# The second image held in one tile: its transforms moved to the lead's end, its scale chain into the steps

## The chip, the cores and the metric

One Trainium2 chip, all 8 cores, one program on each. The batch of 16 images is shared out, two to a core, and the cores don't talk to each other. The metric is the device time of one execution in microseconds (us), that of the slowest core.

## What is computed

`x` is 16 x 96 x 128 x 128 in float32. It goes through a group normalisation (32 groups of 3 channels), then a convolution in three branches of 32 channels, a full 3x3 convolution of the 96 channels, and `x` is added:

```python
xn = group_norm(x)                      # 32 groups
x_0, x_05, x_1 = xn[:, :32], xn[:, 32:64], xn[:, 64:]
x_0  = conv3x3(x_0, conv0_w * gate(mean(x_0)))
alpha = 0.1 + 0.8 * sigmoid(mlp(mean(x_05)))
Fre  = frft2d(x_05, alpha)              # two 128x128 complex matrices, left and right
Mix  = conv1x1(concat(real, imag), conv05_w * gate)
x_05 = abs(frft2d(Mix, -alpha)) / (H * W)
x_1  = irfft2(conv1x1(rfft2(x_1), conv1_w * gate(mean(x_1))))
out  = conv3x3(concat(x_0, x_05, x_1), conv2_w) + conv2_b + x
```

The fractional Fourier transforms need alpha, and alpha needs the statistics of channels 30 to 65 (the groups that channels 32 to 63 lie in). The gates and the scales of the normalisation need those of all 96.

## The kernel before, in words

Each core runs a program written out by hand for every engine: queues on TensorE (`pe`), ScalarE (`act`), VectorE (`dve`), GpSimd (`pool`) and SyncE (`sp`, which issues nearly all transfers), tied by semaphores. There is no scheduler: the order within a queue is the order of the code, and a wait holds up all that stands behind it in that queue.

The parts, in order of time, for image 0 and image 1 of a core:

- **Start.** Image 0 is loaded whole into the tile `first`, 96 channels in 16 cuts of 6. VectorE takes statistics of channel pairs, first those of channels 30 to 65, makes alpha and from it the matrix of the turn (`ghi`, `glo`).
- **Lead.** `LEAD_STEPS` = 17 steps (`lead(i)`). Each does one pair of channels of image 0's middle branch: `turn_in_rows` (L832 to L834), ScalarE's copy `keep_rows` (L1200), VectorE's `low_rows` (L1800), `turn_in_columns` (L856 to L858), ScalarE's copy `keep_turned` (L1210). A value is split into a high and a low part (`xhi`, `xlo`, `thi`, `tlo`). Beside it each lead step does a pair of the third branch (`transposes` L874, `conjugates` L885), five pairs ahead of the turn, and so goes over to image 1 (j >= 16) in step 11. The results are stored to planes in DRAM. The remaining statistics and image 0's scale chain (means, variances, square root, two layers, sigmoid, mixing weights, scaled weights, kept weights) are threaded through the steps, one part a step on each engine.
- **Second weights.** The weights of the last convolution `w2raw` are the last of nine `set_loads`. ScalarE scales them in six parts in lead steps 0 to 5 (L1105, `second_weights`), GpSimd adds them up into `u2`.
- **Between.** `CONJ_BETWEEN` = 2 steps (t = -2, -1).
- **Steps.** 64 steps (t), 32 per image, each four rows of output of the first stage: `first_conv_and_mixes` (L904, L913, L924) reads the planes and flipped strips (`flip_strips`, L1914) that SyncE loads two steps ahead; ScalarE and GpSimd make squares, sums (L1399) and roots (L1246); VectorE makes the `windows` (L1774 to L1792) into `tb`; TensorE makes the products of the last convolution from them (L949), 48 matmuls in a step, in each fourth step 72, from t = 5 on. VectorE folds the results (`fold_half`), GpSimd sums (`combine`, L1347) and issues the transfer that adds `x` in flight (`add_residual`, L1360), and SyncE stores.
- **Image 1's own lead** runs within image 0's steps: one pair of the turn a step in t = 2 to 17, conjugates until t = 8. It uses one bank for rows and one for columns, where image 0's has two of each.
- **Image 1's chain before.** VectorE reads all of image 1 once more in 24 pieces of 512 columns (`piece`, L1543, twelve loads of 512 KB) in lead steps 5 to 12 and runs one scale chain for everything, alpha too, from half step -14 on (`beside`). Pairs for the turn and the conjugates are loaded a second time (`load_pair`, `load_conj`, 128 KB each).
- **Tail.** The last products, the edge products (L965), the last jobs' `combine`, `add_residual` and stores; `finish_edge` on VectorE (L1957, L1962) for the last four rows.

Lines that the steps below touch:

```python
BEFORE = 5
CONJ_BETWEEN = 2
PAIR_AT = 2
UNITS_AT = (0, 2, 4, 6, 9, 11, 13, 15, 18)   # product units by step of a batch of 8
...
                if part == 0:
                    act.wait_ge(setup_in, 16 * len(set_loads))
```

Of the kernel before, what the change touches and what calls it, by code (L numbers as in the profile page):

```python
# [9 lines left out]
ALU = mybir.AluOpType  # L10
ACT = mybir.ActivationFunctionType

N = 128
# [10 lines left out]
PIECE = 512  # L24
THIRDS = C * HW // N // (8 * PIECE)
PIECES = 8 * THIRDS
# [9 lines left out]
CUTS = C // CUT  # L36

# [9 lines left out]
assert S == G and S % GROUP == 0 and THIRDS == 3 and C * HW == N * PIECES * PIECE  # L47
# [8 lines left out]
CONJ_BETWEEN = 2  # L56
STATISTICS_A_STEP, FIRST_SUMS = 6, 3
SUMS_FROM, PIECES_A_STEP = 5, 3
STAT_BUFFERS = 6
RAW_BUFFERS = 4  # L60
# [3 lines left out]
FIRST_FLIP = -2  # L64
THIRDS_AT, MEANS, VARIANCES, ROOTS, SCALES = -14, -12, -10, -10, -6
LAYERS, LOGITS, SIGMOIDS, TURNS, SINES = -5, -5, -5, -5, -5
TABLE, MATRIX, PLANES0, PLANES1, MIXING, SUMS = -5, -4, 0, 0, -2, 2
KEEP = 24
PAIR_AT = 2
CONJ_AT = -(BEFORE + LEAD_STEPS + CONJ_BETWEEN - PAIRS)  # L70
# [37 lines left out]
def constants():  # L108
# [23 lines left out]
    for k, src in enumerate((0, G, 2 * G)):  # L132
        sel[src + n % G, k, n] = 1
    quarter = (3 * n[:, None] + np.arange(3)) // 4
    c = np.arange(C)
    same_group = n[:, None] // 4 == c // 3
    means = np.zeros((N, N + 4 * C))
    means[:, 0:N] = (n[:, None] // 4 == n // 4) / 12
    means[:, N:N + C] = same_group / 12
    means[:, N + C:] = (quarter[:, :, None] == c).reshape(N, 3 * C) / 4  # L140
# [7 lines left out]
            "c_means": means.astype(f32), "c_own": own.astype(f32), "c_sgn": sgn.astype(f32),  # L148
# [3 lines left out]
def build(nc, x, out, cs):  # L152
# [5 lines left out]
    x_stat = x.rearrange("n c h w -> n (c h w)").rearrange("n (p f) -> n p f", p=N)  # L158

    x_img = x[:, G:C].rearrange("n (t c) h w -> n t h c w", t=2)  # L160
# [9 lines left out]
    with ExitStack() as ctx:  # L170
# [18 lines left out]
        tb_flat = sb("tb", [N, 2 * TAPS * BATCH * (N + 2)])  # L189
        tb = tb_flat[0:C, :].rearrange("p (a b c d) -> p a b c d", a=2, b=TAPS, c=BATCH)  # L190

        turn_planes = [sb(f"turn_planes{i}", [N, 2, 4, N]) for i in range(2)]
        stats = sb("stats", [N, PIECES, 6])
        mv = sb("mv", [N, THIRDS, 2])
        w_mix = sb("w_mix", [N, 4, 2 * G])
        sel, means = sb("sel", [C, 3, N]), sb("means", [N, N + 4 * C])
# [7 lines left out]
        gm, chm, dev, ssq = sb("gm", [N, 1]), sb("chm", [C, 2]), sb("dev", [N, 3]), sb("ssq", [N, 3])  # L204
        sd, t96, gap = sb("sd", [C, 1]), sb("t96", [C, 2]), sb("gap", [C, 1])
        hid, hidb, hidw = sb("hid", [NH, 1]), sb("hidb", [NH, len(BLOCKS)]), sb("hidw", [NH, 5 * G])
        mean3 = sb("mean3", [N, 1])
# [22 lines left out]
        prow = sb("prow", [2, 2, 3, N])  # L230
        pimg = sb("pimg", [N, 4, N])

        arena = sb("arena", [N, 19208 + (RAW_BUFFERS - 2) * 2 * N + (CONJ_BUFFERS - 2) * 4 * N])
        at = [0]

        def carve_from(tile, *dims):
# [1845 lines left out]
```

## Time and profile before

| | us |
|---|---|
| median of 2 runs | 465.92 (465.72 to 466.13) |
| the profiled execution | 465.94 |
| span of its slowest core (7) | 464.2 |
| spans of the eight cores | 457.3 to 464.2 |
| mean granted clock of TensorE, core by core | 0.961 to 0.970 |

A span runs from a core's first to its last instruction; the profiled execution's time has 1.7 us around it. Busy time of an engine counts its working instructions, not its waits. Line numbers (L904) are those of the kernel before. All rows are from core 7.

### The profile page before, as it was taken

Reading aid. Unit: us, or ns where it says so; the run is one execution under the profiler, and the core shown is the slowest. Engines: PE = TensorE matmul, PEld = TensorE weight load, DVE = VectorE, ACT = ScalarE, POOL = GpSimd, SP = SyncE. Lnnn points to the kernel's source line nnn. Section 1 sums busy time; section 2 is a strip of 40 time slices with the busy share of each in tenths; the row PEclk is TensorE's granted clock in tenths of the full one; section 3 lists DMA queues with packets and bytes.
Section 4 is the critical chain, followed back from the end, with each engine's and each line's share of the span. In section 5 each row is a group of like instructions: output and inputs, shape, how many; then the busy total and the mean of one; then the engine's idle time right before and its main releaser. Section 6 shows DMA issues by size and latency. Waiting matters only on the chain.

```text
span 464.2 us, 15507 instructions; the slowest of 8 cores (457.3 to 464.2 us)
## 1 busy us (share of the span) xinstructions
PE 403.4 (87%) x5974; PEld 298.2 (64%) x5974; DVE 357.0 (77%) x1029; ACT 283.6 (61%) x612; POOL 160.1 (35%) x184
## 2 busy tenths in 40 slices
PE   0567996957889999999998998999999999899990
PEld 0456996944666776677666765566666666566780
DVE  3765799637999788888687987788879889798842
ACT  1325774664677556675677776768677677577310
POOL 1101234101432234344344435335255444345451
PEclk9997997987999999999999999999999999999996
DMA  7998999486898777987889899998997998987576
GB/s 197 229 232 249 226 263 306 136 222 152 192 216 196 177 195 164 228 186 191 190 208 217 229 221 195 237 224 196 250 250 180 239 230 193 228 198 192 133 151 145
DMA packets 88382, 95.87 MB, mean 207 GB/s; under 512 B 9384, under 2 KB 72694, under 8 KB 88310
## 3 DMA queue, kind: packets, MB, share of 16 engines
q1 hardware_dynamic: 84326, 82.50, 69.5%
q0 software_dynamic: 3984, 12.39, 15.7%
q8 instruction: 48, 0.79, 0.8%
q14 instruction: 24, 0.20, 0.2%
HBM read 69.04 MB, written 25.82 MB: 204 GB/s over the span
## 4 chain that ended last, share of the span: by engine, by line
PE 58%; DMA 12%; SPq 11%; DVE 7%; issue 5%; ACT 3%; POOL 1%; POOLq 0%; DVEq 0%; ACTq 0%
PE bank L949 24%; PE bank L904 12%; DMA arena<-planes 10%; SPq L518 4%; PE bank L856 4%; PE bank L858 3%; PE bank L857 3%; PE bank L885 2%; PE bank L832 2%; PE bank L833 1%; PE bank L834 1%; POOL arena L1399 1%; SPq L564 1%; SPq L590 1%; DMA tb<-in_w 1%
## 5 line engine op out<-in xcount | busy, mean ns | idle before, releaser
L949 PE MATMUL bank<-tb,u 96*32 96x256 f32 x3456 | 199.0, 378 | 0.0
L949 PEld LDWEIGHTS bank<-tb,u 96*32 96x32 f32 x3456 | 129.3, 109 | 55.4 <-issue 0.7
L904 PE MATMUL bank<-arena,cur_w 128*32 128x256 f32 x768 | 96.4, 383 | 13.4 <-DVE arena L1915 10.1
L1399 POOL TENSOR_TENSOR arena<-arena 128x256 f32<-128x256 f32 x64 | 52.1, 815 | 158.0 <-ACT arena L1191 118.1
L904 PEld LDWEIGHTS bank<-arena,cur_w 128*32 128x32 f32 x768 | 49.8, 110 | 46.4 <-issue 12.0
L1191 ACT ACTIVATE arena<-bank 128x512 f32<-128x512 f32 x64 | 38.2, 597 | 60.6 <-PE bank L913 60.4
L913 PE MATMUL bank<-arena,cur_freq 101*32 101x256 f32 x512 | 67.8, 385 | 0.0
L1387 POOL TENSOR_TENSOR xlo<-arena,xhi 128x256 fp32r<-128x256 f32 x32 | 24.4, 762 | 116.5 <-ACT xhi L1110 53.7
L1237 ACT ACTIVATE dr<-bank,cur_bf 64x256 f32<-64x256 f32 x128 | 60.2, 471 | 1.8 <-PE bank L927 0.4
L1246 ACT ACTIVATE dr<-arena 32x256 f32<-32x256 f32 x128 | 52.9, 413 | 8.8 <-POOL arena L1399 5.0
L1774 DVE SCALAR_TENSOR_TENSOR arena<-dr 96x256 f32<-96x256 f32 x65 | 34.0, 523 | 28.7 <-ACT dr L1246 28.0
L1360 POOL DMA_DIRECT2D arena<-in_x x51 | 44.2, 1056 | 8.4 <-POOL arena L1399 4.8
L1784 DVE TENSOR_TENSOR arena<-dr 96x384 f32<-96x384 f32 (+1 forms) x65 | 43.0, 661 | 0.0
L1200 ACT ACTIVATE thi<-bank 128x512 fp32r<-128x512 f32 x32 | 19.1, 597 | 35.3 <-PE bank L834 35.2
L1800 DVE TENSOR_TENSOR tlo<-bank,thi 128x512 fp32r<-128x512 f32 x32 | 22.1, 690 | 22.8 <-ACT thi L1200 22.6
L924 PE MATMUL bank<-arena,cur_fft 128*32 128x256 f32 x256 | 39.3, 383 | 0.0
L856 PE MATMUL bank<-ghi,thi 128*128 128x256 f32 x128 | 38.8, 303 | 0.2 <-DVE tlo L1800 0.2
L1182 ACT ACTIVATE arena<-arena,cur_rb 128x256 f32<-128x256 f32 x60 | 36.1, 602 | 1.5
L857 PE MATMUL bank<-glo,thi 128*128 128x256 f32 x128 | 36.8, 287 | 0.0
L858 PE MATMUL bank<-ghi,tlo 128*128 128x256 f32 x128 | 36.8, 287 | 0.0
L1347 POOL TENSOR_TENSOR arena<-arena 128x512 f32<-128x512 f32 x24 | 32.7, 1361 | 10.1 <-DVE arena L1744 8.5
L1914 DVE COPY arena<-arena 64x1016 f32<-64x1016 f32 x32 | 23.7, 741 | 14.3 <-DMA arena<-planes 13.5
(201 smaller groups left out, 714.7 us busy)
## 6 DMA issues: line engine op xcount, KB each, us to landing
arena<-in_x POOLq DMA_DIRECT2D x24, 384.0 KB, 6.6
out<-arena SPq DMA_DIRECT2D x24, 384.0 KB, 4.0
planes<-turn_planes SPq DMA_DIRECT2D x32, 256.0 KB, 4.1
arena<-in_x SPq DMA_DIRECT2D x32, 256.0 KB, 5.3
arena<-planes SPq DMA_DIRECT2D x32, 256.0 KB
arena<-in_x SPq DMA_DIRECT2D x124, 64.0 KB, 4.5
arena<-in_x SPq DMA_DIRECT2D x62, 128.0 KB, 4.5
arena<-planes SPq DMA_DIRECT2D x62, 128.0 KB, 5.2
```

The lines of the kernel that those rows point to most:

```text
L856: mm(y, thi[b][:, cut], high, start=(part == 0), stop=False)
L857: mm(y, thi[b][:, cut], low_part, start=False, stop=False)
L858: last = mm(y, tlo[b][:, cut], high, start=False, stop=(part == 1))
L904: last = mm(ps_c0[2 * odd * G:(2 * odd + 1) * G, 0:2 * N], cur_w0[n % 2][:, dw, odd, :], here[:, :, dw:dw + N], start=(dw == 0), stop=(dw ...
L913: last = mm(ps_mix[(1 + 2 * odd) * G:(2 + 2 * odd) * G, part * 2 * N:(part + 1) * 2 * N], cur_freq[n % 2][0:C + NP, part * G:(part + 1) * ...
L924: last = mm(ps_c0[(1 + 2 * odd) * G:(2 + 2 * odd) * G, 0:2 * N], cur_fft[n % 2][:, :], mixed(1, odd), start=True, stop=(s > 0 or odd == 1))
L949: last = mm(bank[j * G:(j + 1) * G, w * 2 * N:(w + 1) * 2 * N], u2[:, m, dw, third * G:(third + 1) * G], tb[:, g % 2, m, 2 * quarter:2 * q ...
L1237: op = act.activation(dr[0:2 * G, k * ROWS + odd:(k + 1) * ROWS:2, :], strip(ps_c0[both, 0:2 * N]), ACT.Identity, bias=cur_bf[n % 2][both, ...
L1246: op = act.activation(dr[2 * G:3 * G, k * ROWS + odd:(k + 1) * ROWS:2, :], strip(sq[(1 + 2 * odd) * G:(2 + 2 * odd) * G, 0, :]), ACT.Sqrt)
L1360: pool.dma_start(flat(tile), rows, accum_op=ALU.add).then_inc(res_in[slot], 16)
L1399: pool.tensor_tensor(sq[:, 0, :], sq[:, 0, :], sq[:, 1, :], ALU.add).then_inc(sum_sb, 1)
L1784: tt(dif[0:C, a:z], span(was + 1 + a, z - a), span(was - 1 + a, z - a), ALU.subtract)\
```

## The change

Channels 30 to 95 of image 1 are loaded once, in 11 cuts of 6 channels (384 KB each), one per lead step, into a tile of their own, `held`; statistics, turn and conjugates all read it there. Channels 0 to 29 follow in five cuts into the same tile's free part in steps 0, 3, 6, 9 and 12. Image 1's chain is split as image 0's is: alpha from channels 30 to 65 in lead steps 4 to 16 (`second_turn`), the scales and weights from all channels in steps 2 to 26 (`later`). The pieces, `means` and their buffers go. Four steps stand between lead and steps (`BETWEEN` = 4), and the turn of image 1 runs in t = -3 to 12 (`PAIR_AT` = -3), its conjugates until t = 6. `w2raw` is loaded in lead step 2 under a semaphore of its own and used by ScalarE in lead steps 5 to 10. Image 0's sums of constants and what follows move one or two lead steps back. `tb` holds five slots of two windows instead of two of eight, with a wait for the reader at every second step. In the tail the residual of the last job is loaded ahead into `xlast` and VectorE adds it (`fold_last`) instead of GpSimd's sum and adding transfer; the edge goes the same way.

```diff
-CONJ_BETWEEN = 2
-SUMS_FROM, PIECES_A_STEP = 5, 3
+BETWEEN = 4
+HELD_FROM, TURN_SUMS = 4, 9
+WEIGHTS_FROM, WEIGHTS_LOAD = 5, 2
-PAIR_AT = 2
+LATER_FROM, LATER_SUMS = 2, 17
+PAIR_AT = -3
...
+            def load_held(cut):
+                channel = G - 2 + cut * CUT if cut < HELD // CUT else cut * CUT - HELD
+                at_ = held_at(channel)
+                sp.dma_start(held[:, at_:at_ + CUT, :], x[1, channel:channel + CUT].rearrange("c h w -> h c w"))\
+                  .then_inc(held_in[cut], 16)
...                                                   # SyncE, steps
+                if t % 3 == 0 and t // 3 < CUTS - HELD // CUT:
+                    sp.wait_ge(xs_sb, PAIRS + t + 2)
+                    sp.wait_ge(bn_sb, C // 2 + (G + 4) // 2)
+                    load_held(HELD // CUT + t // 3)
...                                                   # SyncE, lead
+                if i < HELD // CUT:
+                    load_held(i)
+                if i == WEIGHTS_LOAD:
+                    sp.dma_start(w2raw[0:C], cs["w2"]).then_inc(w2_in, 16)
...                                                   # TensorE
+            def second_turn(i):
+                if i == TURN_SUMS + 1:
+                    turn_means(1)
+                if i == TURN_SUMS + 2:
+                    turn_variances(1)
+                if i == TURN_SUMS + 4:
+                    turn_logit(1)
+                if i == TURN_SUMS + 7:
+                    make_g(1)
+                    make_rows(1)
...                                                   # VectorE, lead
+            def second_turn(i):
+                turn_pairs, conj_pairs = range(G - 2, 2 * G + 2, 2), range(2 * G + 2, C, 2)
+                at_ = 3 * (i - HELD_FROM)
+                for channel in (*turn_pairs, *conj_pairs)[max(at_, 0):max(at_, 0) + 3] if at_ >= 0 else ():
+                    statistics(1, channel)
+                if i == TURN_SUMS:
+                    turn_sums(1)
+                if i == TURN_SUMS + 2:
+                    deviations_a(1)
+                if i == TURN_SUMS + 3:
+                    plus_epsilon_a(1)
+                if i == TURN_SUMS + 4:
+                    hidden_a(1)
+                if i == TURN_SUMS + 6:
+                    turns_of(1)
+                if i == TURN_SUMS + 7:
+                    scaled_vectors(1)
+                    table(1)
...                                                   # VectorE, steps, ahead of windows(t)
+            def later(t):
+                if 0 <= t - LATER_FROM < (G - 2) // 2:
+                    statistics(1, 2 * (t - LATER_FROM))
+                if t == LATER_SUMS:
+                    sums(1)
+                if t == LATER_SUMS + 1:
+                    deviations(1)
+                if t == LATER_SUMS + 2:
+                    plus_epsilon(1)
+                if t == LATER_SUMS + 3:
+                    scales(1)
+                if t == LATER_SUMS + 4:
+                    hidden_weighted(1)
+                if t == LATER_SUMS + 5:
+                    logits(1)
+                if t == LATER_SUMS + 6:
+                    mixing_weights(1)
+                    fft_weights(1)
+                if t == LATER_SUMS + 7:
+                    scaled_weights(1)
+                if t == LATER_SUMS + 8:
+                    keep_weights(1)
...                                                   # VectorE, between
-            for t in range(-CONJ_BETWEEN, 0):
+            for t in range(-BETWEEN, 0):
+                if t == PAIR_AT - 1:
+                    copy_g(1)
+                    plane_rows(1)
+                if t == PAIR_AT:
+                    planes(1, 0)
+                    planes(1, 1)
                 if pair_at(t) is not None:
                     low_rows(1, pair_at(t))
                 if pair_at(t + 1) is not None:
                     high_pair(1, pair_at(t + 1))
+            flip_strips(0)
...                                                   # VectorE, tail
+            def fold_last(job, res):
+                dve.wait_ge(half_sb, half_done(job, 1))
+                mids = rows_of(mid2[middle][p, tiles], 0)
+                tt(rows_of(res[p], 0), rows_of(res[p], 0), mids, ALU.add)
+                stt(rows_of(res[p], 2), mids, 4.0, rows_of(res[p], 2), ALU.mult, ALU.add).then_inc(last_sb, 1)
+                dve.wait_ge(c2_ps, done(3 * job + 2))
+                tt(out4[slot][p, 0, tiles], one, out4[slot][p, 2, tiles], ALU.add)
+                tt(out4[slot][p, 3, tiles], two, out4[slot][p, 1, tiles], ALU.add).then_inc(half_sb, 1)
...
+                tt(ost[slot][p, tiles], ost[slot][p, tiles], res[p], ALU.add).then_inc(px_sb, 1)
```

## Rows read from the trace of the kernel before

**Rows 1.** The page: busy time of each engine, share of the span, instructions.

```profile
PE 403.4 (87%) x5974; PEld 298.2 (64%) x5974; DVE 357.0 (77%) x1029; ACT 283.6 (61%) x612; POOL 160.1 (35%) x184
```

**Rows 2.** Stretches: length, busy us of each engine (instructions), clock, DMA share, GB/s.

```profile
100.00:107.30 7.30, 5.05 (x26) 3.45 (x26) 2.50 (x11) 4.51 (x12) 0.00 (x0) 0.53 0.55 158
...
150.00:250.00 100.00, 99.58 (x1508) 69.08 (x1511) 79.53 (x206) 66.49 (x142) 38.05 (x44) 1.00 0.81 194
250.00:430.90 180.90, 170.28 (x3090) 119.02 (x3086) 151.89 (x448) 130.55 (x284) 78.10 (x87) 1.00 0.93 216
```

**Rows 3.** Timeline of ScalarE in the lead: start, length, instruction, idle before it.

```profile
36.06 0.92 ACT L1105 ACTIVATE tb<-tb 96x864 f32<-96x864 f32 x1 [6.74 <-DMA tb<-in_w]
...
57.82 1.28 ACT L1125 ACT_TABLE_LOAD   x1
59.12 0.20 ACT L1125 ACTIVATE sd<-sd 96x1 f32<-96x1 f32 x1
```

**Rows 4.** Timeline of TensorE in the lead: lead steps 1, 5, 10, 14, its end.

```profile
29.05 0.36 PE L832 MATMUL bank<-ghi,xhi 128*128 128x256 f32 x1
...
51.77 0.36 PE L832 MATMUL bank<-ghi,xhi 128*128 128x256 f32 x1
...
68.05 0.36 PE L832 MATMUL bank<-ghi,xhi 128*128 128x256 f32 x1
...
87.02 0.37 PE L832 MATMUL bank<-ghi,xhi 128*128 128x256 f32 x1
...
87.83 0.28 PE L856 MATMUL bank<-ghi,thi 128*128 128x256 f32 x1
...
89.27 0.60 PE L885 MATMUL bank<-mats,arena 128*128 128x128 f32 x4
...
102.12 1.23 PE L885 MATMUL bank<-mats,arena 128*128 128x128 f32 x4 [3.91 <-ACT arena L1219]
```

**Rows 5.** Timeline of TensorE: steps 0, 5, 6, 11, 12, 13, 23, 62.

```profile
107.33 0.41 PE L904 MATMUL bank<-arena,cur_w 128*32 128x256 f32 x2 [0.16 <-issue]
...
134.24 0.41 PE L904 MATMUL bank<-arena,cur_w 128*32 128x256 f32 x2
...
141.30 0.38 PE L904 MATMUL bank<-arena,cur_w 128*32 128x256 f32 x1
...
176.22 0.38 PE L904 MATMUL bank<-arena,cur_w 128*32 128x256 f32 x1
...
182.58 0.38 PE L904 MATMUL bank<-arena,cur_w 128*32 128x256 f32 x1
...
190.24 0.38 PE L904 MATMUL bank<-arena,cur_w 128*32 128x256 f32 x1
...
246.69 0.41 PE L904 MATMUL bank<-arena,cur_w 128*32 128x256 f32 x2
...
425.86 0.41 PE L904 MATMUL bank<-arena,cur_w 128*32 128x256 f32 x2 [0.38 <-ACT arena L1178]
```

**Rows 6.** Timeline of VectorE: mixing weights of image 0 and of image 1.

```profile
71.40 0.83 DVE L1627 TENSOR_TENSOR new_freq<-gates 32x32 f32<-32x32 f32 x1
...
109.52 0.40 DVE L1620 SCALAR_TENSOR_TENSOR gates<-gates,w_mix 128x256 f32<-128x256 f32 x1
...
112.19 0.21 DVE L1643 TENSOR_SCALAR bmir<-cols,cst 128x1 f32<-128x1 f32 x1
```

**Rows 7.** Groups by line: count, busy us and mean ns, idle before them.

```profile
L1465 DVE BATCH_NORM_STATS2 tb<-arena 128x6 f32<-128x256 f32 x48 | 17.3, 418 | 4.6 <-DMA arena<-in_x 4.6
L1543 DVE BATCH_NORM_STATS2 stats<-tb 128x6 f32<-128x512 f32 x24 | 15.0, 679 | 0.0
```

**Rows 8.** Timeline of GpSimd: the last job's adding transfer is issued.

```profile
452.37 1.62 POOL L1360 DMA_DIRECT2D arena<-in_x  x2 [0.30 <-POOL arena L1347]
```

**Rows 9.** Timeline of SyncE's queue: the edge store, its last.

```profile
460.45 0.88 SPq L724 DMA_DIRECT2D out<-arena  x1
```

**Rows 10.** Timeline of VectorE: its last operation.

```profile
454.73 0.69 DVE L1962 TENSOR_TENSOR arena<-arena 96x512 f32<-96x512 f32 x1
```

More of the change, by code:

```diff
@@ L253, in build @@
         at[0] = 0
-        raw_f = [carve(2, N) for _ in range(2)]
-        raw_h = [carve(2, N) for _ in range(RAW_BUFFERS)]
         x0raw = [carve(4, N) for _ in range(2)]
@@ L280, in build @@
         sig_a = carve_from(tb_flat, 1)
-        at[0] = tb_flat.shape[1] // 2
-        stat_raw = [carve_from(tb_flat, 2 * PIECE) for _ in range(STAT_BUFFERS)]
+        at[0] = (G + 4) * N
+        sums_m = (first_sums, sums_of(held.rearrange("p a b -> p (a b)")))
+        dev_a, sq_a, ssq_a = (tile[:, 0:12, :] for tile in first_sums[2:5])
         table_load = sb("table_load", [1, 1])
@@ L1438, in _ @@
             pool.wait_ge(credited, 1)
-            for t in range(-CONJ_BETWEEN, 0):
+            for t in range(-BETWEEN, 0):
                 if pair_at(t + 1) is not None:
@@ L1943, in step @@
                 full, at_ = divmod(t, BATCH)
-                wide = done(3 * job_of(0, full - 2, 2) + 2) if at_ == 0 and full >= 2 else None
-                windows(t, k, tb[0:C, full % 2, :, at_, 1:N + 1], top=(s == 1), bottom=(s == 0), wide=wide)
+                quarter = at_ // 2
+                reader = JOBS * full + (quarter - 1 - JOBS if quarter else -JOBS - 1)
+                wide = done(3 * reader + 2) if at_ % 2 == 0 and reader >= 0 else None
+                windows(t, k, tb[0:C, quarter_slot(full, quarter), :, at_ % 2, 1:N + 1],
+                        top=(s == 1), bottom=(s == 0), wide=wide)
@@ L1946, in step @@
                 if e == BATCH - 1 and batch >= 1:
                     fold_half(*image_batch(batch - 1), 2, 1)
-                beside(2 * t + 1)
-            def finish_edge():
-                job = job_of(NS, 0, 0)
-                slot, p = job % OUT_BUFFERS, slice(0, C)
+            def fold_last(job, res):
+                slot, middle = job % OUT_BUFFERS, job % 2
+                bank = ps_c2[half_bank(job, 2)]
+                p, tiles = (slice(0, C), slice(0, 1)) if job == EDGE_JOB else (slice(0, N), slice(0, 2))
+                one, two = (bank[p, w * 2 * N:(w + 1) * 2 * N].rearrange("p (a b) -> p a b", a=2)[:, tiles]
+                            for w in range(2))
+                dve.wait_ge(half_sb, half_done(job, 1))
[5 more added lines that the diff above has]
+                tt(out4[slot][p, 3, tiles], two, out4[slot][p, 1, tiles], ALU.add).then_inc(half_sb, 1)
```

487 lines of the change are left out of this document (190 added, 297 removed).

## Prediction

> **What bounds the kernel now.** I read the page's busy times first: TensorE is busy for 403.4 of the slowest core's 464.2 us, VectorE for 357.0 [rows 1]. Averages hide stages, so next comes a table of stretches. Where first-image or second-image convolution steps run, TensorE is the limit: 99.6 of 100 us busy between 150 and 250, with VectorE at 79.5, and 170.3 of 180.9 after 250, with the DMA engines at 0.93 [rows 2]. Between 100 and 107.3 TensorE is busy only 5.05 us and its granted clock is 0.53, that is mostly the lower level of 1.2 GHz [rows 2]. So there are three places where this change can win or lose: the lead (27 to 107 us), the 64 steps, and the tail. The timelines of single engines give each boundary: I take the first matmul of L832 as the start of a lead step and of L904 as that of a step.
>
> The profiled execution took 465.94 us, its span is 464.2, so 1.7 lie around it; the median of the runs is 465.92, the same. The sum is made against 465.94.
>
> **1. The ScalarE wait in lead step 0.** ScalarE's first part of the second convolution's weights waits for all nine set loads, of which the weights come last; it sat idle 6.74 us until they landed [rows 3], and the conjugate copies behind it held TensorE, so that lead step 1 starts at 29.05 and lead step 5 only at 51.77 [rows 4]: 22.7 us. The change loads these weights in lead step 2 under their own semaphore and uses them from lead step 5; the 256 KB of `means` is gone too. Without the wait a lead step is rows 0.81, columns 1.44 [rows 4], conjugates and transposes some 0.8, plus the small plane products: about 3.6 each, 14.4 for four. VectorE keeps up (16 statistics by 0.36, five low-row subtractions by 0.6, small copies: 11.8 us). Lead step 5 starts at about 43.4: 8.4 earlier. Bounds: 6 (the wait alone) to 9. On SP's queue the weights' load now stands behind three 384 KB loads and ahead of the conjugates' stores; ScalarE wants it some 8 us after its issue, and if it were late, ScalarE would wait again, at most the 6.7 of before.
>
> **2. Lead steps 5 to 9.** VectorE loses three 0.6 us pieces a step and gains three statistics: 24 pieces cost 15.0 us in all, 48 statistics 17.3 [rows 7], 33 of the new 48 in the lead. These steps are held by TensorE and by ScalarE's table loads, which stay: before, 51.77 to 68.05 [rows 4]; I give them the same 16.3. Credit for the lighter VectorE: 0 here, and 0 to 3 in the range. The statistics' loads are issued four lead steps (12 us) ahead and land in about 7, so VectorE's new waits on them cost nothing; if one is late, the low rows behind it and TensorE's columns wait with it.
>
> **3. Lead steps 10 to 16.** Before: 68.05 to 102.12, 34.1 us [rows 4], with a wait for the mixing weights and at the end 3.9 idle while the second image's whole scale chain (three table loads) finishes. After, the wait for constant sums moves one step back, but the second image's turn chain is threaded through the same steps: sums at VectorE's lead step 9, means on TensorE at 10, variances 11, root 12, logit 13, sigmoid 14, sine 15, matrix 16. Each is waited for within its own step, behind other work. My walk, engine by engine with the durations above: TensorE waits about 4 at lead step 10 (turn sums stand behind the mixing weights on VectorE), 3.5 at 13 (root, then 1.0 us of kept weights, statistics and hidden layer ahead of the logit), a table load each in 12, 14 and 15. Lengths 7.8, 6.1, 2.9, 7.5, 4.2, 3.7, 3.7: 35.9, 1.8 more than before. So the gain at the end of the lead is 8.3 - 1.8 = 6.5. Bounds for the 1.8: -5 (VectorE has slack everywhere) to +7 (each of the seven meetings costs a further 0.7).
>
> A table load takes 1.28 us and the next instruction starts 0.02 after it [rows 3]; the change has two more of them. The Trainium skill's page ScalarE: Activation LUTs (What ACT_TABLE_LOAD costs) adds about 1.38 us of drain to each switch; by that the two extra ones would cost 2.8 us more and the sum would come to 459.0. The row shows no such gap, so it is left out.
>
> **4. Between lead and step 0.** Two steps become four, and the last three carry pairs of the second image. Before: 102.12 to 107.33, 5.2 us [rows 4, 5]. After: copy of the matrix and plane rows (2.7) and the first split give about 3.6 before the first rows product; then rows 0.81, ScalarE's copy 0.60, VectorE's low rows 0.69 stand one behind the other, since the second image has one bank for rows, and each further pair adds columns 1.44 and a conjugate, 4.1 a pair. 3.6 + 2.2 + 2 x 4.1 + the flip of strips that now stands behind the last low rows (1.2) = 15.2. Cost: 10.0, bounds 7 to 15.
>
> **5. Steps 0 to 4.** Before 26.9 us, 5.38 a step [rows 5], held by VectorE (mixing weights of the second image, planes), a late planes transfer and the first pairs. After: the mixing and the SP waits for pair loads are gone, but every step has a pair, two conjugate copies, and a root table load in step 0. I take 5.3 a step: 0.4 gained; bounds -4 to +5.
> Step 5 then starts at 134.24 - 6.5 + 10.0 - 0.4 = 137.3.
>
> **6. Steps 5 to 22.** TensorE is the limit, so work that leaves them shortens them. Before, pairs ran until step 17: steps 5 to 22 took 246.69 - 134.24 = 112.45. A step costs 7.06 with pair and conjugates (134.24 to 141.30), 6.36 with a pair (176.22 to 182.58), 7.66 with a pair and a third product (182.58 to 190.24), and 4.59 on average with neither (39 steps from 246.69 to 425.86) [rows 5]. After: 5, 6 at 7.06; 7, 9, 10, 11 at 6.36; 8, 12 at 7.66; step 13 with columns alone some 5.6; 14 to 22 at 4.59: 14.1 + 25.4 + 15.3 + 5.6 + 41.3 = 101.7, 10.7 less. The 15 remaining statistics (0.36 each, steps 2 to 16) fit VectorE's free fifth [rows 2]. SP's new waits before the late loads (`xs_sb`, `bn_sb`) are met two steps earlier; behind them stand stores and the next strips, so a miss would stall step t+2; I cost it at nothing. The finer windows' slots wait for a product that ended at least two steps before: nothing.
>
> **7. The second image's scale chain in steps 17 to 25.** It adds about 8 us of VectorE, and its mixing weights (VectorE 109.52 to 112.4, 2.9 us; up to 4.9 in the lead, where single operations took 0.83 instead of 0.17 [rows 6]) come in step 23 ahead of that step's windows, while TensorE waits for them at its end. The windows of the step before, fold halves and a flip stand ahead of it, so that VectorE gets there about 3.7 us (my estimate) into a step of 3.9: TensorE waits 3.7 + 2.9 - 3.9 = 2.7, and 0.3 elsewhere: +3.0, bounds 0 to 9. What is late next are windows 23, with two steps to spare. From there to step 63 nothing changes: 0.
>
> **8. The tail.** Before, the last job goes GpSimd sum, accumulating transfer from 452.37 [rows 8], landing at about 460.4, and only then do its store and the edge store (issued 460.45 [rows 9], end 464.2) go. VectorE's own last operation ends at 455.4 [rows 10]. After, the residual is in SBUF and VectorE adds it: last operation at about 455.2, edge store right behind it, then the same 3.75: 459.0. Gain 5.2; bounds 2 (the job before still uses such a transfer, issued one job earlier, and three stores queue) to 6. SP's wait ahead of the early load is on step 61, long past.
>
> Sum: -6.5 + 10.0 - 0.4 - 10.7 + 3.0 - 5.2 = -9.8, rounded to **456.2 us** (ratio 0.979). About 2% is what a measurement of this kernel can tell from no change, and 456.6 is that line.
>
> **Rivals.**
> A, **slower**: the pairs outside their cover run at the lower clock. TensorE was granted 0.53 after an idle of 3.9 [rows 2, 4]; the new between stage idles a quarter of the time and the lead has two idles of about 4. The stretch of 7.3 us at 0.53 cost about 3.4. One or two such are in my sum, as in the trace of before; from three more on the gain is gone, and five more give 473. For it: idles of 3.7 and more. Against: leads of 2.8 us with short gaps keep full clock. The Trainium skill's TensorE: Matmul & The Clock Gate (The HAM clock gate) says that the clock is throttled by default and that activity releases it. Chance 0.08, 467 to 475.
> B, **the burst costs more**: the chain in steps 17 to 25 meets GpSimd and a table change, 5 more: 461. VectorE's 84% in these steps speaks for it. 0.17.
> C, **the lead uses the lighter VectorE and the 4.5 MB fewer transfers**: 4 off lead steps 10 to 16 and 3 off the between stage: 449. Against: the chain's meetings. 0.26.
> D, **the tail is hidden anyway**: the second-last job's accumulating transfer ends last; only 2 of 5.2 come: 459.4. 0.07. That the loads aren't held at all is excluded by the diff.
> The forecast itself, 453 to 459.5, has 0.42, of which 0.24 lies below 456.6. So faster by over 2%: 0.24 + 0.26 = 0.50; within: 0.18 + 0.17 + 0.07 = 0.42; slower: 0.08. Range 447 to 464: it leaves out A and the ends of C.
>
> **What the profile after would show.** Term 1: no idle at ScalarE's first weight part, lead step 5 before 45. Term 3: TensorE waits for VectorE's turn sums and hidden layer near lead steps 10 and 13. Term 4: 13 to 17 us between the lead's last step and step 0. Term 6: steps of 4.6 from step 14. Term 7: one TensorE wait of 2 to 4 us before constant sums in step 23. Term 8: no GpSimd transfer for the last job, end within 4 us of VectorE's last operation. The prediction is wrong if terms 3 to 5 add more than 10, or if the steps without pairs don't fall to 4.6 because transfers or VectorE hold them.

## The result, and the profile after

Prediction 456.2 us (447 to 464); measured 485.23 (median of 11 runs, 483.7 to 514.4) against 467.86 for the kernel before on the same chip (10 runs). The ratio is 1.038, interval 1.031 to 1.046: slower, where faster was forecast. In every execution of that measurement at least one pair of cores ran a long stretch at a granted clock of 0.81; in three later measurements few executions do, and there the changed kernel is 0.5 to 0.7% slower than the kernel before: 1.006 (1.002 to 1.009), 1.007 (1.003 to 1.011), 1.005 (1.002 to 1.008). So there are two things to explain: the first measurement's 485 us where the later ones have 470, which is a matter of clock, and the 4 us by which the changed kernel is slower in all of them, where 10 fewer were forecast. (The record has no number for the chip of the first measurement. It is called the first chip here and the others the second to fifth, but it may be one of these at another hour.)

The cores of the changed kernel's profiled execution (484.57 us), span and mean granted clock:

```profile
core 1: 480.1 us, clock 0.910
core 2: 482.8 us, clock 0.907
...
core 4: 461.4 us, clock 0.967
core 5: 465.4 us, clock 0.960
```

Cores 0 to 3, 6 and 7 are alike, 4 and 5 are the pair that escaped. Stretches of core 1 (length, busy us of each engine with its instructions, clock, DMA share, GB/s), columns as in [rows 2]:

```profile
94.00:95.40 1.40, 1.28 (x11) 1.07 (x9) 0.58 (x4) 1.39 (x4) 0.32 (x2) 1.00 0.91 165
95.60:100.00 4.40, 3.27 (x26) 2.31 (x26) 2.65 (x10) 3.17 (x9) 0.00 (x0) 0.81 0.75 215
...
150.00:250.00 100.00, 100.00 (x1294) 62.91 (x1290) 77.91 (x208) 59.29 (x124) 31.68 (x35) 0.81 0.64 163
250.00:255.00 5.00, 5.00 (x82) 2.72 (x77) 4.09 (x15) 3.72 (x9) 1.38 (x2) 0.81 0.98 242
256.00:270.00 14.00, 14.00 (x244) 8.54 (x240) 12.73 (x45) 9.47 (x21) 4.46 (x5) 1.00 0.63 137
```

and of core 4:

```profile
95.60:100.00 4.40, 3.14 (x26) 2.03 (x25) 2.93 (x9) 2.22 (x7) 0.72 (x1) 0.99 0.69 188
...
100.00:107.00 7.00, 6.01 (x30) 5.61 (x29) 1.41 (x4) 1.15 (x3) 0.73 (x1) 0.52 0.48 147
107.00:150.00 43.00, 34.14 (x322) 27.41 (x321) 27.42 (x67) 25.68 (x52) 11.12 (x13) 0.92 0.63 169
150.00:250.00 100.00, 98.93 (x1566) 65.80 (x1567) 91.77 (x256) 68.33 (x144) 38.99 (x41) 1.00 0.75 192
250.00:427.40 177.40, 167.10 (x3008) 116.17 (x3004) 150.87 (x456) 129.39 (x279) 74.84 (x84) 0.99 0.90 217
```

Both cores show TensorE as good as full between 150 and 250, but core 1 gets 1294 matmuls done and core 4 gets 1566: a busy share says nothing of the clock. The level is neither of the two of [rows 2]. On core 1 it comes between 95.4 and 95.6 us and goes between 255 and 256, while TensorE stays as busy as before; over the six cores it comes at 94.8 to 95.7 and goes at 255.2 to 255.8. Over all 14 executions whose cores are on record, cores with it have a mean span of 482.9 us (64 cores), the others 464.6 (48 cores).

Everything that concerns the kernel itself is therefore read from cores without it. Timeline of TensorE of core 4, the rows that answer to [rows 4, 5] (start, length, instruction, idle ahead of it): lead step 5, the second turn's means, the matrix, the first three pairs of the second image, steps 0, 2, 5, 23, constant sums, step 62.

```profile
42.54 0.36 PE L810 MATMUL bank<-ghi,xhi 128*128 128x256 f32 x1
...
67.14 0.63 PE L733 MATMUL bank<-tb,ones 128*128 128x48 f32 x2 [4.10 <-DVE tb L1470]
...
95.33 0.60 PE L951 MATMUL bank<-el,mats 128*128 128x256 f32 x2
...
100.29 0.56 PE L810 MATMUL bank<-ghi,xhi 128*128 128x256 f32 x1
...
111.03 0.36 PE L810 MATMUL bank<-ghi,xhi 128*128 128x256 f32 x1
...
115.24 0.41 PE L882 MATMUL bank<-arena,cur_w 128*32 128x256 f32 x2 [3.03 <-DVE arena L1876]
...
127.03 0.46 PE L882 MATMUL bank<-arena,cur_w 128*32 128x256 f32 x2 [2.48 <-DVE arena L1876]
...
145.75 0.41 PE L882 MATMUL bank<-arena,cur_w 128*32 128x256 f32 x2
...
248.38 0.39 PE L882 MATMUL bank<-arena,cur_w 128*32 128x256 f32 x2
...
255.74 0.22 PE L789 MATMUL bank<-new_freq,bsel 96*5 96x64 f32 x1 [3.28 <-DVE bmir L1597]
...
429.42 0.41 PE L882 MATMUL bank<-arena,cur_w 128*32 128x256 f32 x2 [0.38 <-ACT arena L1158]
```

Lead steps 1 to 5 and steps 5 to 22 came nearly as forecast. What did not: step 0 waits 3.03 us and step 2 2.48 for L1876, the reversal of the strips on VectorE (step 4 waits 2.15 for it too). VectorE's own timeline around step 0 shows why it is late:

```profile
112.66 0.69 DVE L1754 TENSOR_TENSOR tlo<-bank,thi 128x512 fp32r<-128x512 f32 x1 [3.38 <-ACT thi L1180]
...
113.58 0.69 DVE L1875 COPY arena<-arena 64x1016 f32<-64x1016 f32 x1
114.19 0.70 DVE L1876 COPY arena<-arena 64x8 f32<-64x8 f32 x1
...
120.53 0.69 DVE L1754 TENSOR_TENSOR tlo<-bank,thi 128x512 fp32r<-128x512 f32 x1 [5.64 <-ACT thi L1180]
```

It stood 3.4 us waiting for the rows of the last pair between, and the reversal was queued behind. In step 0 the same wait is 5.6 us. VectorE is idle in these waits; what stands behind them in its queue is late with it.

The tail, VectorE's last operations and SyncE's last stores, answers to [rows 8 to 10]: GpSimd has no transfer after 450 us.

```profile
453.96 1.22 DVE L1929 TENSOR_TENSOR arena<-arena 128x1024 f32<-128x1024 f32 x1
...
457.86 0.69 DVE L1929 TENSOR_TENSOR arena<-arena 96x512 f32<-96x512 f32 x1
```

```profile
454.87 2.70 SPq L608 DMA_DIRECT2D out<-arena  x3
458.58 0.32 SPq L717 DMA_DIRECT2D out<-arena  x1
```

**Where the time is.** One core is no good ruler here, since the spans of equal cores differ by 7 us. This table gives, for each kernel, stage lengths from the first matmul of each step's first convolution (L904 before, L882 after), averaged over the cores without 0.81 of its profiled executions; "changed" is three executions on three chips.

```
us, mean of cores      step 0 at  0-4   5-22   23-31  32-61  tail  span
before                   106.3   26.3  112.5   41.4  136.4  37.2  460.1
changed (24 cores)       115.6   31.1  103.1   45.7  136.4  32.1  464.0
 difference               +9.3   +4.8   -9.4   +4.3    0.0  -5.1   +3.9
 forecast                 +3.5   -0.4  -10.7   +3.0    0.0  -5.2   -9.8
before + w2 load         104.6   27.5  112.5   41.2  136.0  37.3  459.0
before + new end         105.8   26.1  112.5   41.0  136.7  32.1  454.2
before + both (16)       105.3   26.5  112.5   41.3  136.7  32.1  454.3
changed, w2 back (16)    119.7   31.5  103.5   46.1  137.0  32.2  470.0
changed, 2 between       107.3   30.8  109.0   46.0  136.2  32.0  461.2
changed, flip early      113.0   29.5  103.7   45.6  136.3  32.0  460.1
changed, sums later (6)  114.5   31.6  103.2   44.0  136.9  32.0  462.3
2 between + sums later   106.3   30.7  109.0   44.1  136.6  32.0  458.8
flip early + sums later  112.7   29.7  103.6   44.3  136.6  32.0  458.9
changed, hole in step 3  125.4   31.2  103.3   46.6  137.7  32.0  476.3
```

8 cores where nothing is said. Below, "mean core span" is the mean over all cores without 0.81 in all executions of a kernel (standard error 0.3 to 0.6 us): 460.2 to 461.5 for the kernel before on four chips, 464.4, 464.4 and 464.8 for the changed one. The table is from one or two executions of a kernel, so its spans stray from these means by up to 1 to 2 us.

### The profile page after: what moved, and what is told of

Read it like the earlier page. It is cut to its first block and busy times, and to the rows that moved or that the text cites. A ratio compares the mean times of both kernels' runs of the same rounds, so it can differ in the third digit from the quotient of the medians.

```text
span 482.8 us, 15545 instructions; the slowest of 8 cores (461.4 to 482.8 us)
## 1 busy us (share of the span) xinstructions
PE 429.2 (89%) x5972; PEld 312.3 (65%) x5972; DVE 360.3 (75%) x1064; ACT 288.2 (60%) x620; POOL 155.7 (32%) x181
## 5 line engine op out<-in xcount | busy, mean ns | idle before, releaser
L927 PE MATMUL bank<-tb,u 96*32 96x256 f32 x3456 | 209.5, 394 | 0.0
L927 PEld LDWEIGHTS bank<-tb,u 96*32 96x32 f32 x3456 | 132.4, 113 | 63.2 <-issue 0.4
L882 PE MATMUL bank<-arena,cur_w 128*32 128x256 f32 x768 | 102.5, 402 | 13.8 <-DVE arena L1876 10.0
L882 PEld LDWEIGHTS bank<-arena,cur_w 128*32 128x32 f32 x768 | 50.7, 114 | 48.8 <-issue 11.4
L891 PE MATMUL bank<-arena,cur_freq 101*32 101x256 f32 x512 | 71.7, 403 | 0.0
L1754 DVE TENSOR_TENSOR tlo<-bank,thi 128x512 fp32r<-128x512 f32 x32 | 22.0, 687 | 51.2 <-ACT thi L1180 49.2
L1728 DVE SCALAR_TENSOR_TENSOR arena<-dr 96x256 f32<-96x256 f32 x65 | 32.9, 506 | 32.1 <-ACT dr L1226 30.7
L834 PE MATMUL bank<-ghi,thi 128*128 128x256 f32 x128 | 42.0, 328 | 2.3 <-DVE tlo L1754 2.3
L902 PE MATMUL bank<-arena,cur_fft 128*32 128x256 f32 x256 | 41.7, 405 | 0.0
L835 PE MATMUL bank<-glo,thi 128*128 128x256 f32 x128 | 39.8, 311 | 0.0
L836 PE MATMUL bank<-ghi,tlo 128*128 128x256 f32 x128 | 39.7, 310 | 0.0
L1371 POOL TENSOR_TENSOR xlo<-held,xhi 128x256 fp32r<-128x256 f32 x16 | 13.9, 870 | 69.4 <-issue 24.9
L834 PEld LDWEIGHTS bank<-ghi,thi 128*128 128x128 f32 x128 | 28.5, 223 | 10.3 <-issue 5.6
L1331 POOL TENSOR_TENSOR arena<-arena 128x512 f32<-128x512 f32 x23 | 31.1, 1352 | 6.0 <-DVE arena L1698 4.4
```

The source lines that it names most:

```text
L834: mm(y, thi[b][:, cut], high, start=(part == 0), stop=False)
L835: mm(y, thi[b][:, cut], low_part, start=False, stop=False)
L836: last = mm(y, tlo[b][:, cut], high, start=False, stop=(part == 1))
L882: last = mm(ps_c0[2 * odd * G:(2 * odd + 1) * G, 0:2 * N], cur_w0[n % 2][:, dw, odd, :], here[:, :, dw:dw + N], start=(dw == 0), stop=(dw ...
L891: last = mm(ps_mix[(1 + 2 * odd) * G:(2 + 2 * odd) * G, part * 2 * N:(part + 1) * 2 * N], cur_freq[n % 2][0:C + NP, part * G:(part + 1) * ...
L902: last = mm(ps_c0[(1 + 2 * odd) * G:(2 + 2 * odd) * G, 0:2 * N], cur_fft[n % 2][:, :], mixed(1, odd), start=True, stop=(s > 0 or odd == 1))
```

## The experiments

**The small parts by themselves.** The weights' own load, on the kernel before:

```diff
-  ... (b05rows[:, :], cs["b05rows"]), (w2raw[0:C], cs["w2"])]
+  ... (b05rows[:, :], cs["b05rows"])]
...                                                   # SyncE, lead
+                if i == 2:
+                    sp.dma_start(w2raw[0:C], cs["w2"]).then_inc(w2_in, 16)
...                                                   # ScalarE
-                    act.wait_ge(setup_in, 16 * len(set_loads))
+                    act.wait_ge(w2_in, 16)
...
-                if i < len(SECOND_WEIGHTS):
-                    second_weights(i)
+                if 0 <= i - 5 < len(SECOND_WEIGHTS):
+                    second_weights(i - 5)
```

> The kernel before with one part of the change alone: the 3x3 weights of the second convolution come by a load of their own, started in lead step 2, and ScalarE's six scalings of them begin in lead step 5, not 0. Theory 1 (the lower granted clock of 0.81 on pairs of cores comes from the lead's matmuls running without the 6.7 us hole at lead step 0): the 0.81 stretch appears here too, on one pair of cores or more, and the slowest core stands near 470 to 478. Theory 2 (it comes from what the change does after the lead, the second image's turned pairs ahead of the loop): no 0.81 here; the lead's end comes up to 8 us earlier and the time is 3 to 8 us under the kernel before, 0.983 to 0.994 of it. Theory 3 (it is a state of the chip that any of these kernels meets equally): it shows as often here as in the kernel before.

Measured: 465.0 us against 467.9, ratio 0.997 (0.992 to 1.001); mean core span 459.7 against 461.5. No core fell to 0.81 in the 10 executions, nor in the 13 of the kernel before on this chip, so of the clock this run tells nothing. The gain is 1.8 us, not the 3 to 8 expected and not 8.4. The early start itself is there: on the mean of the cores of one execution each, lead step 5 starts at 43.4 instead of 50.7, 7.3 earlier. It is then lost within the lead: 4.8 us are left at lead step 10, 1.6 at lead step 11. Lead steps 5 to 9, which now hold ScalarE's six parts, take 18.8 us instead of 16.3, and at lead step 10 TensorE waits longer for VectorE's mixing weights. Here are this wait on core 4, in this run and in the kernel before, and two of the waits ahead of it in this run (core 4, 30 to 70 us: in all, times, longest):

```profile
73.89 0.27 PE L814 MATMUL bank<-new_freq,bsel 96*5 96x64 f32 x1 [6.68 <-DVE bmir L1646]
...
74.49 0.27 PE L811 MATMUL bank<-new_freq,bsel 96*5 96x64 f32 x1 [3.93 <-DVE bmir L1643]
```

```profile
ACT turn_planes L1213 <- DMA planes<-turn_planes: 3.8, 1, 3.8
DVE stats L1546 <- DMA tb<-in_x: 3.6, 1, 3.6
```

So in the kernel before VectorE is the next bound. What makes it late there, the transfers of the pieces or its place in the order, was not tried by itself.

The new end (`xlast`, `fold_last`, no accumulating transfer for `LAST_JOB`), on the kernel before:

> The kernel before with the new end alone (last residual loaded ahead, VectorE adds it, no accumulating transfer for the last job). The prediction's term was -5.2 us, after's trace shows 32.0 us from step 62 to the end against 38.3: so 0.986 to 0.989 of the kernel before, with the same clock on all cores by theories 1 and 2. If the rival of a hidden tail held it would be 1.00.

Measured: 0.987 (0.979 to 0.995), mean core span 456.2, tail 32.1 us against 37.2, as expected. Both together:

> Both small parts on the kernel before: the weights' own load and the new end; the second image is still loaded twice and its transforms stay in the loop. By theory 2 the gains add: 9 to 14 us under the kernel before, 0.970 to 0.981 of it, with no 0.81 clock. By theory 1 the lead's gain turns into a loss on the pairs that fall to 0.81: slowest core 465 to 472, cores outside the fall near 452.

Measured: 0.984 (0.976 to 0.992), mean core span 454.5, 7.0 less than the kernel before and not the 9 to 14 expected, and again with more rounds on another chip:

> The kernel before with the two small parts (the weights' own load, the new end) once more, with more rounds, beside the changed kernel. On the first try 0.984 of the kernel before, interval 0.976 to 0.992; expected 0.982 to 0.988. On the 0.81 clock: theory 4 (the changed kernel's lead, in which all cores return to full clock at 90 us straight into dense steps, meets it more often) expects it in fewer executions here than in the changed kernel beside it; theory 3 (it comes to any of these kernels with a chance that the chip sets) expects like shares.

460.8 us against 467.6, ratio **0.9815 (0.977 to 0.986)**, mean core span 454.3. These two parts alone beat both kernels. By difference everything else in the change (the tile of its own, the second turn in the lead, four steps between) costs 464.4 - 454.3 = 10 us on the same chip.

**The hole back.** The changed kernel with the weights in the setup loads and ScalarE's parts from lead step 0:

> The changed kernel with the weights' load back among the setup loads and ScalarE's scalings back at lead step 0, so that the 6.7 us hole at lead step 0 returns. By theory 1 the 0.81 clock goes or becomes rare, and the slowest core is at 463 to 470, under the changed kernel's 485. By theory 2 the 0.81 stretch stays, and the time is that of the changed kernel plus up to 8 us (485 to 493), with cores outside the fall at 461 to 470.

Measured: 476.0 us, 1.015 (1.007 to 1.024), mean core span 469.2. No core was at 0.81, here or in the kernel before beside it, so it does not decide between the theories. On another chip:

> The changed kernel with the 6.7 us hole at lead step 0 back, on one more chip. Time as before: mean core span 4 to 5 us above the changed kernel's. On the 0.81 clock: if the unbroken stretch from 29 to 66 us matters (all cores there in the same state at the same time), it is rarer here than in the changed kernel beside it; on its first chip no core fell in 4 executions, which says little where none of the other kernels' 31 executions fell either.

474.9 us, 1.013 (1.008 to 1.018), mean core span 468.2. The early load is worth 4 to 5 us in the changed kernel, against 1.8 in the kernel before. Lead step 5 starts 6.1 us later without it and the matrix comes 4.4 later (means of the cores); of the difference, 1.4 comes from lead steps 5 to 9, which take 16.3 us with ScalarE's parts ahead of them and 17.7 with the parts in them. The hole is smaller than in [rows 3], 3.84 us; 256 KB of `means` are no longer loaded, which may be why:

```profile
32.67 0.92 ACT L1083 ACTIVATE tb<-tb 96x864 f32<-96x864 f32 x1 [3.84 <-DMA tb<-in_w]
```

**The 0.81 clock.** Is it the kernel's, and if so, of which stretch?

> The changed kernel once more, beside the others of this call on one chip. Theory 1 (the 0.81 clock belongs to this kernel's pattern of TensorE work): pairs of cores fall to 0.81 from 95 to 255 us in nearly every execution, their mean clock is near 0.91 and their span 478 to 485, the others' 461 to 468. Theory 3 (a state of the chip on which it was timed first): no core under 0.94, time 466 to 471.

Measured: 470.5 us, ratio 1.006; one of 11 executions had cores (four) below 0.94. Twice more:

> The changed kernel once more, for the 0.81 clock. If it hangs on the chip alone and the kernel only meets it: no more than one execution in ten with a pair of cores under 0.94, as on the second chip (1 of 11), and a time 0.5 to 1% above the kernel before. If this chip is like the first one: nearly every execution has such a pair, 484 to 490, while the kernel before beside it has few.

> The changed kernel on one more chip, beside the same kernels. Executions with no core under 0.94: 469 to 471, 1.005 to 1.007 of the kernel before. Theory 3: pairs at 0.81 in a share like that of the kernels beside it. Theory 4: in a clearly larger share (the first chip: 14 of 14 against at most 1 of 10; the two others: 3 of 21 against 6 of 44).

469.9 us both; 2 of 10 and 1 of 12 executions. A hole in TensorE's work (SyncE chains three one-row loads; in the second kernel one, at lead step 14):

```diff
+                if i == 3:
+                    sp.wait_ge(ht_ps, 9)
+                    for hop in range(3):
+                        sp.dma_start(hole_tile[:, :], cs["b2c"][0:1, 0:2]).then_inc(hole_in, 16)
+                        sp.wait_ge(hole_in, 16 * (hop + 1))
 ...
+                if i == 3:
+                    pe.wait_ge(hole_in, 48)
```

> The changed kernel with a hole of 5 to 7 us put into TensorE's work at the end of lead step 3 (it waits there for a chain of three one-row loads); nothing else changes. Theory 1a (0.81 follows from the lead running without a hole from 29 to 64 us): no 0.81, all cores near the undisturbed ones plus the hole, 466 to 472 for the slowest. Theory 1b (it follows from what all eight cores do together at 90 to 95 us, wherever they come from): 0.81 as often as in the changed kernel, 484 to 492.

Measured: 481.7 us, no core below 0.94 in 4 executions, mean core span 475.5: the hole cost 10.7 us, more than was meant, as the granted clock was 0.5 from about 43 to 53 us with it. Four executions on a chip where the changed kernel fell in 1 of 11 tell nothing of theory 1a (0.81 follows from the unbroken lead) against 1b (it follows from what the cores do at 90 to 95 us).

> The changed kernel with a hole of about 2 us put into TensorE's work at the end of lead step 14, at 88 us, just ahead of the dense last steps of the lead; nothing else changes. Theory 1a: the 0.81 clock stays as frequent, 484 to 488 for the slowest. Theory 1b: it goes or becomes rare, 466 to 472.

Measured: 477.6 us, mean core span 468.4. The hole came out at 4.08 us, at 90.7:

```profile
94.74 0.58 PE L817 MATMUL bank<-ghi,xhi 128*128 128x256 f32 x1 [4.08 <-DMA hole_tile<-in_b2c]
```

and 2 of 6 executions had four cores below 0.94, so it did not take the 0.81 away. Executions with a core below 0.94, by chip: second chip 0 of 13 of the kernel before, 0 of 22 of its variants and the changed one's; third, 1 of 19 before, 1 of 11 changed, 3 of 21 variants; fourth, 5 of 25, 2 of 10, 13 of 26; fifth, 2 of 20, 1 of 12, 2 of 19. Taken together: kernel before 8 of 77, changed kernel 4 of 33. On the first chip it was 14 of 14 for the changed kernel; of the kernel before only the times are on record there, and 1 of 10 (483.9) looks like it. What follows: the 0.81 clock comes to the kernel before too, and on the three chips where both ran no oftener to the changed one (4 of 33 against 8 of 64). The shares of single kernels scatter widely (fourth chip: 2 of 10 and 13 of 26 for nearly the same work). Theory 1 is not shown and not excluded: on the third and fifth chips the changed kernel and its variants fell in 0 of 10 executions with a hole early in the lead and in 6 of 47 without, which is too few to tell. Why the first measurement gave 0.81 to the changed kernel always and to the other hardly ever is open: no later run came to show it, so nothing could be tried on it.

**The steps between.**

```diff
-BETWEEN = 4
+BETWEEN = 2
-PAIR_AT = -3
+PAIR_AT = -1
```

> The changed kernel with 2 steps between lead and loop, not 4: the second image's turned pairs start at step -1, not -3, so that two more of them run inside the loop. The prediction put 15.2 us on the four steps between and the trace of after shows 19.5, at half clock, and 30.5 against 26.5 for the loop's steps 0 to 4. Theory A (the steps between are latency chains that cost about 4.2 us each whatever TensorE has to do): cores outside the fall gain 3 to 7 us over the changed kernel's 464.6 mean. Theory B (the work only moves, and each pair costs its time in the loop): 0 to 2 us. On the 0.81 clock: if it comes from the lead alone it stays as frequent; if the steps at 95 us matter it may change.

Measured: 465.7 us, 0.997 (0.993 to 1.001), mean core span 460.1, 4.7 below the changed kernel on the same chip: theory A (each step between costs its chain). By the table step 0 comes 8.3 us earlier and steps 5 to 22 give back 5.9, for two pairs more in them: a pair ahead of the loop costs 4.1, in the loop 3. The table's spans differ by 2.8 only (the row of 2 between is one execution); where the other 1.9 of the 4.7 lies is not shown.

**The first reversal.**

```diff
                     high_pair(1, pair_at(t + 1))
-            flip_strips(0)
+                if t == -2:
+                    flip_strips(0)
```

> The changed kernel with VectorE's reversal of the first strips two steps ahead of the loop, not after the last step between. In the trace it starts at 114.7 us, behind the remainder of the last turned pair, and TensorE's step 0 waits 3.0 us for it, though the strips lie there since about 104 us. Theory A (VectorE's order puts the reversal on the path): step 0 starts 1.5 to 3 us earlier and the mean core span falls by 1 to 3 us. Theory B (step 0 then waits for something else in the same place, or loop steps 0 to 4 take the time back in their own chains): less than 1 us.

Measured: mean core span 460.5 against 464.4 on the same chip, 3.9 less (24 cores; no ratio, since only one of 4 executions had all cores above 0.94). Theory A, and more than its 3. By the table step 0 starts 2.6 us earlier and steps 0 to 4 are 1.6 shorter; counted from the matrix, step 0 comes after 16.3 us instead of 19.7. Its core 4, VectorE and then TensorE:

```profile
107.48 0.69 DVE L1875 COPY arena<-arena 64x1016 f32<-64x1016 f32 x1
108.08 0.71 DVE L1876 COPY arena<-arena 64x8 f32<-64x8 f32 x1
110.82 0.69 DVE L1754 TENSOR_TENSOR tlo<-bank,thi 128x512 fp32r<-128x512 f32 x1 [2.02 <-ACT thi L1180]
```

```profile
110.30 0.41 PE L882 MATMUL bank<-arena,cur_w 128*32 128x256 f32 x2
```

Step 0 no longer waits; it now starts ahead of the last remainder (L1754 at 110.82), which used to stand in its way.

**The end of the second scale chain.** `constant_sums(1)` on TensorE, `scaled_weights(1)` and `keep_weights(1)` on VectorE each one step later:

```diff
-                if t == LATER_SUMS + 6:
+                if t == LATER_SUMS + 7:
                     constant_sums(1)
```

> The changed kernel with the end of the second statistics chain one loop step later: TensorE's three small products at step 24, not 23, VectorE's scaled weights at 25 and their copy at 26. In the trace of the changed kernel steps 23 and 24 take 7.7 and 6.9 us where those of the kernel before take 4.6 and 5.2, and TensorE waits 3.3 us in step 23 for VectorE's last mixing weight. Theory A (that wait is the cost, and VectorE only trails because of it): steps 23 and 24 come to 9.8 to 11 us together, the mean core span falls by 3.5 to 5 us against the changed kernel. Theory B (VectorE's own work in these two steps, the mixing products on top of the output transforms, is the bound): they stay at 13 to 14.6 us and the span moves by less than 1.5.

Measured: 1.005 (1.000 to 1.009), mean core span 462.3, 2.1 below the changed kernel. The wait is gone and steps 23 and 24 fall from 14.7 us to 10.4, as theory A says, but step 25 grows from 3.9 to 6.0: half of it turned into new waits. Two rows of TensorE replace the 3.28 above (core 0), at the starts of steps 24 and 26:

```profile
253.84 0.41 PE L882 MATMUL bank<-arena,cur_w 128*32 128x256 f32 x2 [1.08 <-DVE arena L1876]
...
265.17 0.41 PE L882 MATMUL bank<-arena,cur_w 128*32 128x256 f32 x2 [1.87 <-DVE arena L1876]
```

VectorE's mixing weights, 13 small operations from 253.51 to 256.00 us, stand between the two reversals. The second is behind them and comes later still. From 248.7 to 266 us VectorE itself waits 0.9 us in all, so in these steps its own work is the bound: theory B holds the other half.

**Together.**

> Two repairs together: 2 steps between lead and loop, and the end of the second statistics chain one step later. By the sum of the single ones (4.7 us measured for the first, 3.5 to 5 expected of the second) the mean core span is 8 to 10 us under the changed kernel, 451 to 456, and the time 0.980 to 0.990 of the kernel before. If the second is bound by VectorE's own work: 0.995 to 1.00.

Measured: 466.3 us, 0.996 (0.991 to 1.000), mean core span 459.4: 5.0 saved, not 8 to 10.

> The changed kernel with both repairs that leave the four steps between as they are: the first reversal two steps ahead of the loop and the end of the second statistics chain a step later. By the sum of the single ones (3.9 us and 2.1 us of mean core span against the changed kernel's 464.4) 458 to 459 for the mean core span, 0.990 to 0.998 of the kernel before in time. If one of them only moved the wait of the other: 460.5.

Measured: 463.7 us, **0.990 (0.987 to 0.994)**, mean core span 458.3, 6.1 saved: the sum of the two. The repaired change beats the kernel before, but not the kernel before with the two small parts alone.

## Why the prediction was wrong, step by step

The sign was wrong, and the time lay outside the range. The steps that failed are 4 and 5, the stage between lead and step 0 and the first five steps. Against the prediction's own terms, on means over cores at full clock (8 of the kernel before, 24 of the changed one) unless a core is named:

**1 to 3, the lead: right in kind, 1.1 us short.** ScalarE's first part has no wait, and lead steps 1 to 4 take 14.3 us (forecast 14.4). TensorE waits 4.10 us at lead step 10 (forecast about 4), and lead steps 10 to 16 take 35.4 (forecast 35.9). Lead steps 5 to 9 take 17.7, where I had given them the same 16.3 and only a credit as a bound: they now hold ScalarE's six parts, and with these back in front, in the runs of "The hole back", they take 16.3. The lead's end came 5.4 us earlier and not 6.5. The 8.4 of term 1 is also no price that can be had by itself: alone on the kernel before that part is worth 1.8, and taken out of the changed kernel 4 to 5.

**4, between lead and step 0: mis-sized, the first failure.** Forecast 15.2 us, measured 19.7 from the matrix to step 0, so the stage costs 14.7 us and not 10.0. That is inside the bounds of 7 to 15, at their far end. With the 1.1 of the lead, step 0 starts at +9.3 where +3.5 was forecast: 5.8 missed. On core 4 the pieces are these. The first rows product comes 4.96 us after the matrix, not 3.6. The two pairs take 6.47 (100.29 to 106.76) and 4.27, not 4.1 each. The last part, rows, copy, remainder and reversal, takes 4.21, not 3.4. The largest piece is the clock: the stretch runs at 0.52 from 100 to 107, as before [rows 2], and the second pair does the same work at full clock in 2.2 us less than the first. I had priced the pairs from rows at full clock, and put the half clock into rival A as something that might come. The first pair takes 6.4 to 6.5 us on 13 of the 24 cores and 4.9 on the others. The reversal behind the last remainder was in the sum; what I did not see is that it need not stand there.

**5, steps 0 to 4: mis-sized, the second failure.** Forecast 26.5, measured 31.1 (30.8 with two steps between, 29.5 with the early reversal). I took 5.3 a step from the five steps of before, of which three carry no pair or only begin with one, and credited the removed mixing weights. Steps 0 to 4 in the kernel before (core 7) and the changed one (core 4):

```profile
107.33:134.24 26.91, 20.64 (x205) 13.86 (x205) 25.02 (x74) 16.36 (x33) 7.98 (x8) 0.94 0.88 195
...
115.24:145.75 30.51, 25.88 (x243) 20.35 (x243) 20.60 (x52) 18.70 (x37) 7.52 (x9) 0.89 0.66 180
```

TensorE's idle time did not grow: 4.65 us in the changed kernel, all of it for the reversals of steps 2 and 4, against 5.3 before. What grew is its busy time, by 5.4 us: more pairs (243 instructions instead of 205) and more of them at half clock (8.1 us of the stage at 0.5 instead of 4.4, so 1.9 us lost by it). The forecast asked what VectorE and SyncE were rid of and gave TensorE's added work nothing. The bound of +5 held the result; my value was at the other end.

**6, steps 5 to 22: right.** 112.5 to 103.1, -9.4 against -10.7.

**7, the scale chain: right in kind, a little small.** The wait before constant sums is 3.28 us in step 23, where 2 to 4 was forecast. Step 24 is 1.7 longer too, so the chain costs 4.3 and not 3.0. (Rival B named VectorE's 84% in these steps; that share is of the stretch from 250 us on [rows 2], and steps 17 to 25 of the kernel before show 79% on core 7.)

**8, the tail: right.** -5.1 against -5.2, shown by the part alone.

5.8 + 5.2 + 1.3 + 1.3 + 0.1 = 13.7, and -9.8 + 13.7 = +3.9: the whole gap on cores at full clock. The prediction named its own sign of failure, terms 3 to 5 adding more than 10, though its sum already had 1.8 + 10.0 - 0.4 = 11.4 there; measured it is 20.6. Rival A named the lower clock in the between stage, which is in it, but its time of 467 to 475 needed five further stretches of it. That the measured 470 of the later measurements falls into that range is luck; the other 15 us of the first one are a clock level that none of the cases had.

## What to carry to other kernels

Work moved out of a saturated loop into the ramp ahead of it is not free there: price it at the clock and the chain length that the ramp has, and count TensorE's own added work there too. When an in-order engine gets a new instruction that waits, look at what is queued behind it; here a copy whose data had lain ready for some 9 us (an estimate, from the loads' issue by 99.3 us and the 5.1 that such loads take to land, against 113.58) held step 0, and moving one call gave 4 us. And build a change in its separable parts: two of this one's gave 1.9%, the rest took it back.

## What the runs showed of the hardware

A third granted clock, 0.81, falls mostly on pairs of cores (0 and 1, 2 and 3, 4 and 5, 6 and 7) or on all four of a die: in 64 of 112 core records of the changed kernel in the first measurement, and in few of any of these kernels later. In both profiled executions that have it (eight cores), it begins at 94.4 to 95.7 us, some 5 us after the cores come back from 0.5 to full clock at the end of the lead, and is over at 254.7 to 255.8, 160 us later, although TensorE is as busy after as before; within it the clock still falls to 0.5 in pauses. It costs a core 18 us in 160. Cores with much the same history up to that moment (core 4 above) don't get it. The Trainium skill's page TensorE: Matmul & The Clock Gate (Seeing it yourself) tells of a limiter that takes a whole die to 13/16 once a third core runs dense matmuls, and holds while the load lasts. The level agrees (0.8125); that it falls on a whole die and holds with the load does not agree with these traces, where single pairs fall (6 and 7 in one execution, 4 and 5 in the other) and come back under full load.
